# Two spiking layers of a macaron block: spike counts in PSUM, two PSUM banks shared by products and transpositions, normalisation on ScalarE

## The chip, the cores and the metric

The kernel runs on one core of a Trainium2 chip. The time is the device time of one execution in microseconds (us). The kernel before takes 3605.1 us (median of 3 runs, 3604.43 to 3607.89).

The engines are called by the profile's names: PE (TensorE, matrix products; PEld is its weight load), DVE (VectorE), ACT (ScalarE), POOL (GpSimd) and SP (SyncE, which issues most DMAs). SBUF is the working memory of 128 partitions, PSUM the accumulator memory that PE writes into, here 8 banks of 512 f32 per partition.

## The reference, cut to what matters

The input is one sequence of 4096 rows of 256 features. Six stages each add to it: a mixture of experts, a linear attention, the experts again, a spiking layer, a softmax attention, and the spiking layer again. The change touches the two spiking layers alone, which share one function. For a normalised x they compute

```
h = square(relu(x @ W_fc.T))          # 1024 hidden features
y = h @ W_proj.T
mem = 0
5 times:  reset = mem > 1
          mem   = 0.9 * mem + y - reset
          spike = mem > 1
x = x + 0.5 * (sum of spikes) / 5
```

Each comparison turns a value into 0 or 1, so the products are made nearly exact: every operand of a product is kept as a rounded first part and a second part (the rest), and three products of parts are added.

## The kernel before, in words

All 4096 rows stay in SBUF as 32 tiles of 128 rows (`core_x`). A spiking layer works in 9 groups: seven of 4 tiles and two of 2 tiles. `FT` is 8: the hidden features come in 8 pieces of 128, called f below.

Every engine runs its own program, written out in the function, and engines meet at semaphores. Nothing is reordered: an engine that waits holds back all that is behind the wait.

PE, for each piece f of a group: one `up` (6 matmuls of 512 columns, for the piece two ahead), then in four of the pieces the `transposes` of one tile of the next group, then `down` (12 matmuls into `yp`, which holds the group's y and has two copies). The products go by turns into three banks `hp0` to `hp2`, the transposed tiles all into a fourth bank `trp`. `up(g, 0)` waits until all second parts of group g's x are there, `down(g, f)` until POOL has made the second part of h, and `down(g, 0)` until DVE has read `yp` for group g - 2 for the last time.

ACT, for each piece: `squares` (relu out of PSUM, then the square twice: as f32 `h` and rounded as `h1`), then `turned_out`, which rounds a transposed tile into `x1`. At a group's head it copies y out of `yp` (`copy_y`).

POOL, for each piece: the subtraction h - h1 (`rest(g, f)`). Once per group it raises the variances of four tiles to the power -0.5. In the first spiking layer it also issues the indirect DMAs (`gather`) which fetch, for each tile, the two rows of the experts' output that belong to each token (`late` in the code); both DMAs of a tile were issued behind every other piece.

DVE: the neuron chain of a group is 14 instructions over all its rows, each waiting for the one before: one comparison (L868, the first spike count), four times decay, reset, count (L871, L875, L880), and one addition to x (L886). Between the steps of the chain of group g - 1 stand, for one tile k at a time: the second part of transposed tile k of group g + 1 (`rest`, L854), the normalisation of tile k of group g + 2 (`normalise`, L99), and in the first layer `arrive` for tile k of group g + 3 (L823 and L826 weigh and add the gathered rows to x, L829 takes the statistics). `EARLY = (3, 4, 6, 7)` says behind how many steps these stand. Seven small instructions on 128x4 follow (`part_var`), and then the remaining steps.

The numbered layers in the order of the program are stage 3 (first spiking layer, with gathers) and stage 5 (second, without).

## Time and profile before

| | |
|---|---|
| device time, median of 3 | 3605.1 us |
| device time of the profiled execution | 3605.64 us |
| its span, first to last instruction | 3603.6 us |
| first spiking layer, first instruction of POOL to last addition to x | 1284 to 1583 us |
| second spiking layer, first statistics to last addition to x | 3365.6 to 3600.4 us |
| starts of the neuron chains, first layer | 1357.5, 1393.1, 1428.4, 1463.5, 1498.6, 1522.6, 1543.0, 1562.2, 1572.9 |
| starts of the neuron chains, second layer | 3406.4, 3433.8, 3459.6, 3486.6, 3513.7, 3540.2, 3560.7, 3579.8, 3590.6 |

A row of a timeline gives the start of an instruction in us from the span's start, how long it took, the engine, its line, the tiles it writes and reads, and in brackets how long the engine was idle before it and what ended that. A start-to-start distance is the cost of an instruction in a row of others. A neuron chain starts with L868.

### The profile page before, as it was taken

The numbers are of one execution on the slowest core, as the hardware profiler recorded it, in microseconds if no ns is written. First come the engines' busy times: TensorE is split into PE (matmuls) and PEld (weight loads), VectorE is DVE, ScalarE is ACT, GpSimd is POOL, SyncE is SP. The second block draws the span as 40 slices with busy tenths as digits, with TensorE's granted clock in tenths as the row PEclk, the third lists the DMA queues.
The fourth block names the chain that finished last, engine by engine and source line by source line (L and its number), as shares of the span: only waits on it lengthen the run. The fifth ranks groups of instructions, "written<-read, shape, count | busy, mean of one in ns | idle before, by whom it ended". The sixth has DMA issues, their size and how long they took to land. (4 is left out here: it accounts for less than half of the span.)

```text
span 3603.6 us, 70800 instructions
## 1 busy us (share of the span) xinstructions
PE 3226.5 (90%) x25849; PEld 2115.9 (59%) x25849; DVE 2447.5 (68%) x3704; ACT 2022.0 (56%) x3991; POOL 1094.4 (30%) x1139
## 2 busy tenths in 40 slices
PE   4999969995999967875699999999999999999897
PEld 3899969994889856764233333333334333333786
DVE  6343456646343449883688888888788888883599
ACT  2355522222355534542177777777687777777564
POOL 1666543311756666532010101010101111010254
PEclk8999989996999979987599999999899999999998
DMA  5355420000255521014010101000000101000000
GB/s 204 117 173 176 152 61 28 25 4 13 94 176 173 174 86 33 15 69 152 20 32 3 31 6 28 11 24 15 16 24 12 28 8 31 2 2 5 24 18 30
DMA packets 122444, 206.71 MB, mean 57 GB/s; under 512 B 18544, under 2 KB 75888, under 8 KB 122096
## 3 DMA queue, kind: packets, MB, share of 16 engines
q1 hardware_dynamic: 109808, 168.53, 14.3%
q0 software_dynamic: 12288, 33.57, 2.9%
q8 instruction: 215, 3.52, 0.4%
q14 instruction: 133, 1.09, 0.1%
HBM read 127.58 MB, written 73.92 MB: 56 GB/s over the span
## 5 line engine op out<-in xcount | busy, mean ns | idle before, releaser
L2095 DVE TENSOR_REDUCE soft4h_top<-soft4h_ap 128x2 f32<-128x1024 f32 (+3 forms) x1152 | 1257.7, 1133 | 269.6 <-PE soft4h_ap L1916 180.8
L2053 ACT ACTIVATE soft4h_p<-soft4h_st 128x512 f32<-128x512 f32 (+3 forms) x2304 | 1175.3, 560 | 358.0 <-PE soft4h_st L1978 303.7
L1978 PE MATMUL soft4h_st<-soft4h_qs,soft4h_ks 50*128 50x512 f32 (+3 forms) x2304 | 787.6, 444 | 3.3 <-issue 3.3
L1916 PE MATMUL soft4h_ap<-soft4h_ks,soft4h_qs 48*128 48x512 f32 (+3 forms) x2304 | 711.7, 446 | 71.2 <-DMA soft4h_ks<-soft_qk_parts 41.6
L2002 PE MATMUL soft4h_op<-soft4h_p,soft4h_vh 128*17 128x256 f32 (+1 forms) x8704 | 713.9, 382 | 8.7 <-ACT soft4h_op_sb L2063 8.1
L1978 PEld LDWEIGHTS soft4h_st<-soft4h_qs,soft4h_ks 50*128 50x128 f32 x2304 | 338.0, 186 | 491.5 <-ACT soft4h_p L2053 392.3
L547 DVE TENSOR_TENSOR experts_h<-experts_h 128x512 fp32r<-128x512 f32 x248 | 211.7, 867 | 398.3 <-ACT experts_h L521 398.3
L1916 PEld LDWEIGHTS soft4h_ap<-soft4h_ks,soft4h_qs 48*128 48x128 f32 x2304 | 313.3, 190 | 143.6 <-DVE soft4h_top L2095 90.1
L468 PE MATMUL experts_yp<-moe_first,experts_h 128*128 128x256 f32 x1984 | 364.5, 282 | 0.0
L2002 PEld LDWEIGHTS soft4h_op<-soft4h_p,soft4h_vh 128*17 128x17 f32 x8704 | 151.5, 95 | 315.3 <-ACT soft4h_p L2053 152.2
L468 PEld LDWEIGHTS experts_yp<-moe_first,experts_h 128*128 128x128 f32 x1984 | 308.7, 188 | 0.7
L1883 POOL TENSOR_SCALAR_AFFINE_SELECT soft4h_p<-soft4h_p 128x256 f32<-128x256 f32 x256 | 103.7, 406 | 615.2 <-ACT soft4h_p L2053 614.6
L468 PE MATMUL experts_yp<-moe_second,experts_h 128*128 128x256 f32 x992 | 277.6, 280 | 0.0
L520 ACT ACTIVATE experts_h<-experts_hp 128x512 f32<-128x512 f32 x248 | 148.6, 599 | 187.9 <-PE experts_hp L461 187.9
L797 POOL TENSOR_TENSOR spikes_h<-spikes_h 128x512 fp32r<-128x512 f32 (+1 forms) x144 | 206.4, 1439 | 156.5 <-ACT spikes_h L738 152.3
L692 PE MATMUL spikes_yp<-spike_first,spikes_h 128*128 128x256 f32 x1024 | 224.9, 300 | 26.9 <-DVE spikes_leak L871 15.6
L461 PE MATMUL experts_hp<-experts_xb,moe_first 128*128 128x512 f32 x736 | 202.0, 396 | 4.0 <-DVE experts_xb L552 4.0
L692 PEld LDWEIGHTS spikes_yp<-spike_first,spikes_h 128*128 128x128 f32 x1024 | 177.4, 200 | 34.2 <-DVE spikes_leak L871 17.7
L1864 POOL TENSOR_TENSOR soft4h_neg_parts<-soft4h_neg,soft4h_zero 128x8 fp32r<-128x8 f32 x64 | 12.7, 198 | 602.8 <-DVE soft4h_neg L2099 602.8
L468 PEld LDWEIGHTS experts_yp<-moe_second,experts_h 128*128 128x128 f32 x992 | 186.8, 188 | 0.7
L429 POOL DMA_INDIRECT slots_x<-moe_xn,core_slot x128 | 127.0, 992 | 147.8 <-POOLq L31 109.4
L731 ACT ACTIVATE spikes_r<-spikes_hp 128x512 f32<-128x512 f32 (+1 forms) x144 | 78.9, 548 | 165.6 <-PE spikes_hp L678 164.3
(248 smaller groups left out, 5004.7 us busy)
## 6 DMA issues: line engine op xcount, KB each, us to landing
moe_raw<-in_up SPq DMA_DIRECT2D x48, 512.0 KB, 3.4
moe_raw<-in_dn SPq DMA_DIRECT2D x48, 512.0 KB, 6.1
experts_xr<-slots_x SPq DMA_DIRECT2D x46, 512.0 KB, 4.4
slots_y<-moe_xn SPq DMA_DIRECT2D x46, 512.0 KB
soft_qk_parts<-soft4p_parts SPq DMA_DIRECT2D x32, 512.0 KB, 2.9
soft4h_qs<-soft_qk_parts SPq DMA_DIRECT2D x384, 32.0 KB
slots_x<-route_blank SPq DMA_DIRECT2D x23, 512.0 KB, 14.9
soft4h_ks<-soft_qk_parts SPq DMA_DIRECT2D x128, 64.0 KB
```

Of the source, the lines that this page charges most:

```text
L429: pool.indirect_dma_start(slots_x[:, :], at, xn[:, t, :], None).then_inc(scattered, 16)
L461: mm = pe.matmul(hp[f][:, :], w[:, c * F + f * P:c * F + (f + 1) * P], v[c], start=(k == 0), stop=(k == 5))
L468: mm = pe.matmul(yp[t // 2][:, t % 2, :], a[:, f, t * P:(t + 1) * P], b[:, f * D:(f + 1) * D], start=(f == 0 and k == 0), stop=(f == FT - ...
L520: act.activation(h[:, f, :], hp[f][:, :], ACT.Silu)
L547: dve.tensor_tensor(h2[:, f, :], h[:, f, :], h1[:, f, :].bitcast(F32), ALU.subtract).then_inc(h_split, 1)
L692: mm = pe.matmul(yp[g % 2][:, t, :], a[:, f % HT, t * P:(t + 1) * P], b[:, f * D:(f + 1) * D], start=(f == 0 and k == 0 and t % 2 == 0), s ...
L797: pool.tensor_tensor(h2[:, n % HT, 0:cols], h[:, n % HT, 0:cols], h1[:, n % HT, 0:cols].bitcast(F32), ALU.subtract).then_inc(h_split, 1)
L1916: return pe.matmul(ap[slot][:, h, 0:width], qs[k][b:b + KA, t * P:(t + 1) * P], ks[k][b:b + KA, c * N:c * N + width], start=True, stop=c ! ...
L1978: pe.matmul(bank[h][:, lo:N], ks[k][b:b + KS, kt * P:(kt + 1) * P], qs[k][b:b + KS, g * N + lo:(g + 1) * N], start=True, stop=True).then_i ...
L2002: mm = pe.matmul(op[strip:strip + M, lo:HN], vh[k][:, kt, h, :], p[i % P_RING][:, h, qh * HN + lo:(qh + 1) * HN], start=(kt == 0), stop=(i ...
L2053: act.activation(p[i % P_RING][:, h, lo:N], st[(2 * i + h) % ST_RING][:, lo:N], ACT.Exp, scale=SCALE).then_inc(m["exp_done"], 1)
L2095: dve.reduce_max(top[g % 2][:, :, t % TG, c:c + 1], ap[slot][:, :, 0:width], AX_X).then_inc(m["a_free"], 1)
```

## The change

1. Banks. `hp0` to `hp2` and `trp` are replaced by `bank0` and `bank1`. `uses` lists products and transpositions in PE's order, and each takes the other bank than the one before it. A use waits for ACT to have emptied the bank two uses back: after the relu for a product, after the second copy for a transposition.
2. The spike counts `spk` move from SBUF into the two banks that this frees.
3. ACT copies a transposed tile twice: rounded into `x1`, and as f32 into a new SBUF tile `xt`. DVE then makes the second parts of a whole group in one subtraction from `xt` (128x1024), behind the seventh step of the neuron chain (`BEFORE_REST = 7`), where it had four of 128x256 straight out of PSUM.
4. The normalisation moves from DVE to ACT as `rstd * x + shift`, four tiles in one go behind the last piece of a group. POOL makes `shift = -mean * rstd` with one more 128x4 instruction behind the power.
5. The new rows (`part`: four `arrive` and the small instructions) stand as a block at the head of a group's DVE program, ahead of the chain, and one group later than before: group g + 2 where it was g + 3. POOL issues one indirect DMA behind every piece where it issued two behind every other.

```diff
-    HT, UT = 4, 3
+    HT, BANKS = 4, 2
...
-    RING = 8
-    EARLY = (3, 4, 6, 7)
+    RING = 2 * TT
+    BEFORE_REST = 7
...
-        y, mem, leak, spk = (s.sb(n, [P, TT, D]) for n in ("y", "mem", "leak", "spk"))
-        hp = [s.ps(f"hp{f}", [P, N]) for f in range(UT)]
-        trp = s.ps("trp", [P, N])
+        y, mem, leak = (s.sb(n, [P, TT, D]) for n in ("y", "mem", "leak"))
+        bank = [s.ps(f"bank{k}", [P, N]) for k in range(BANKS)]
         yp = [s.ps(f"yp{k}", [P, TT, D]) for k in range(2)]
+        spk = s.ps("spk", [P, TT, D])
...
+        uses = [("turn", t) for t in range(TT)] + [("up", 0), ("up", 1)]
+        for g in range(G):
+            for f in range(FT):
+                if f == 0:
+                    uses += [("up", g * FT + 2), ("up", g * FT + 3)]
+                elif 2 <= f and g * FT + f + 2 < G * FT:
+                    uses.append(("up", g * FT + f + 2))
+                if next_tile(g, f) is not None:
+                    uses.append(("turn", next_tile(g, f)))
+        place = {use: n for n, use in enumerate(uses)}
+
+        def wait_free(pe, use):
+
+            if place[use] >= BANKS:
+                kind, n = uses[place[use] - BANKS]
+                pe.wait_ge(relu_done if kind == "up" else xt_done, n + 1)
...
             def transposes(t):
                 pe.wait_ge(xn_ready, t + 1)
-                if t >= TT:
-                    pe.wait_ge(x2_done, t)
+                wait_free(pe, ("turn", t))
...
                 if f == 0:
-                    pe.wait_ge(x2_done, tile + tiles)
+                    pe.wait_ge(x2_done, g + 1)
...
-                if n >= UT:
-                    pe.wait_ge(act_done, n + 1 - UT)
+                wait_free(pe, ("up", n))
...
             def turned_out(t):
                 act.wait_ge(tr_done, t + 1)
-                act.activation(x1[:, :, columns(t)], turned(t).rearrange("p (c n) -> p c n", c=DC), ACT.Copy).then_inc(x1_done, 1)
+                new = turned(t).rearrange("p (c n) -> p c n", c=DC)
+                act.activation(x1[:, :, columns(t)], new, ACT.Copy).then_inc(x1_done, 1)
+                if t >= TT:
+                    act.wait_ge(x2_done, min(t // TT, G - 2) if t < T - TT // 2 else G - 2)
+                act.activation(xt[:, :, t % TT * P:(t % TT + 1) * P], new, ACT.Copy).then_inc(xt_done, 1)
+
+            def normalise(t):
+                if t < T:
+                    act.wait_ge(shift_done, t // TT + 1)
+                    if t >= TT:
+                        act.wait_ge(tr_done, t - TT + 1)
+                    act.activation(xn[:, t % TT, :], x[:, t, :], ACT.Identity, bias=shift[:, t:t + 1],
+                                   scale=rstd[:, t:t + 1]).then_inc(xn_ready, 1)
...
             cast(0)
+            for t in range(TT):
+                normalise(t)
             for t in range(TT):
                 turned_out(t)
...
                         squares(g, 2)
                         squares(g, 3)
+                        if g == 0:
+                            for t in range(TT, 2 * TT):
+                                normalise(t)
...
                     if next_tile(g, f) is not None:
                         turned_out(next_tile(g, f))
+                    if f == FT - 1:
+                        for t in range((g + 2) * TT, (g + 3) * TT):
+                            normalise(t)
...
-                    pool.tensor_tensor(ln["rstd"][:, at], var[:, at], half_neg[:, :], ALU.pow).then_inc(rstd_done, 1)
+                    pool.tensor_tensor(rstd[:, at], var[:, at], half_neg[:, :], ALU.pow).then_inc(rstd_done, 1)
+                    pool.wait_ge(rstd_done, q + 1)
+                    pool.tensor_tensor(shift[:, at], less_mean[:, at], rstd[:, at], ALU.mult).then_inc(shift_done, 1)
...
                     if g == 0:
-                        gather(2 * TT + f)
-                        if f == FT - 2:
-                            part_rstd(2)
+                        for k in range(2):
+                            gather(2 * TT + f, k)
                     else:
-                        if f == (2 if g == 1 else 0):
-                            part_rstd(g + 2)
-                        if f % 2 == 0:
-                            gather((g + 3) * TT + f // 2)
+                        gather((g + 3) * TT + f // 2, f % 2)
+                    if f == FT - 2:
+                        part_rstd(g + 2)
...
-            def rest(t):
-                dve.wait_ge(x1_done, t + 1)
-                at = columns(t)
-                dve.tensor_tensor(x2[:, :, at], turned(t).rearrange("p (c n) -> p c n", c=DC), x1[:, :, at].bitcast(F32),
-                                  ALU.subtract).then_inc(x2_done, 1)
...
+            def rest(g):
+                at, tiles = groups[g]
+                dve.wait_ge(xt_done, at + tiles)
...
+                dve.tensor_tensor(x2[:, :, cols], xt[:, :, own], x1[:, :, cols].bitcast(F32), ALU.subtract).then_inc(x2_done, 1)
...
             part(0)
-            for t in range(TT):
-                normalise(t)
             split(0)
-            for t in range(TT):
-                rest(t)
+            rest(0)
             split(1)
             part(1)
-            for t in range(TT, 2 * TT):
-                normalise(t)
             split(2)
             split(3)
-            for k in range(TT):
-                arrive(2 * TT + k)
-                rest(TT + k)
-            part_var(2)
-            for k in range(TT):
-                normalise(2 * TT + k)
-            part(3)
+            rest(1)
+            part(2)
             for g in range(1, G):
-                done = 0
-                for k in range(TT):
-                    neuron_steps(g - 1, done, EARLY[k])
-                    done = EARLY[k]
-                    if g + 1 < G and k < groups[g + 1][1]:
-                        rest(groups[g + 1][0] + k)
-                        normalise(groups[g + 1][0] + k + TT)
-                    if (g + 3) * TT < T:
-                        arrive((g + 3) * TT + k)
-                if (g + 3) * TT < T:
-                    part_var(g + 3)
-                neuron_steps(g - 1, done, L)
+                if (g + 2) * TT < T:
+                    part(g + 2)
+                neuron_steps(g - 1, 0, BEFORE_REST)
+                if g + 1 < G:
+                    rest(g + 1)
+                neuron_steps(g - 1, BEFORE_REST, L)
             neuron_steps(G - 1, 0, L)
```

DVE's program in the second layer, from the head of one group's chain, before:

```order
L868 TENSOR_SCALAR spikes_spk<-spikes_y 128x1024
L871 SCALAR_TENSOR_TENSOR spikes_leak<-spikes_y,spikes_yp 128x1024
L875 SCALAR_TENSOR_TENSOR spikes_mem<-spikes_y,spikes_leak 128x1024
L854 TENSOR_TENSOR spike_xT<-spikes_trp,spike_xT 128x2x128
L99 TENSOR_SCALAR spikes_xn<-core_x,spikes_ln_mean,spikes_ln_rstd 128x256
L829 BN_STATS spikes_ln_raw<-core_x 128x6
L880 SCALAR_TENSOR_TENSOR spikes_spk<-spikes_mem,spikes_spk 128x1024
L854 TENSOR_TENSOR spike_xT<-spikes_trp,spike_xT 128x2x128
L99 TENSOR_SCALAR spikes_xn<-core_x,spikes_ln_mean,spikes_ln_rstd 128x256
L829 BN_STATS spikes_ln_raw<-core_x 128x6
L871 SCALAR_TENSOR_TENSOR spikes_leak<-spikes_mem,spikes_yp 128x1024
```

The same place now (lines are those of the changed kernel; L903 is the first count, L906 decay, L910 reset, L915 count, L895 the second parts):

```order
L868 BN_STATS spikes_ln_raw<-core_x 128x6 x4
...
L903 TENSOR_SCALAR spikes_spk<-spikes_y 128x1024
L906 SCALAR_TENSOR_TENSOR spikes_leak<-spikes_y,spikes_yp 128x1024
L910 SCALAR_TENSOR_TENSOR spikes_mem<-spikes_y,spikes_leak 128x1024
L915 SCALAR_TENSOR_TENSOR spikes_spk<-spikes_mem,spikes_spk 128x1024
L906 SCALAR_TENSOR_TENSOR spikes_leak<-spikes_mem,spikes_yp 128x1024
L910 SCALAR_TENSOR_TENSOR spikes_mem<-spikes_mem,spikes_leak 128x1024
L915 SCALAR_TENSOR_TENSOR spikes_spk<-spikes_mem,spikes_spk 128x1024
L895 TENSOR_TENSOR spike_xT<-spikes_xt,spike_xT 128x2x512
L906 SCALAR_TENSOR_TENSOR spikes_leak<-spikes_mem,spikes_yp 128x1024
```

The statistics moved ahead of the chain, the four normalisations are gone from DVE, and the four small subtractions became one behind the seventh step.

ACT's program in the second layer around the head of a group, before:

```order
L738 ACTIVATE spikes_h<-spikes_r 128x512
L745 ACTIVATE spikes_y<-spikes_yp 128x1024
L731 ACTIVATE spikes_r<-spikes_hp 128x512
L735 ACTIVATE spikes_h<-spikes_r 128x512
L738 ACTIVATE spikes_h<-spikes_r 128x512
L731 ACTIVATE spikes_r<-spikes_hp 128x512
L735 ACTIVATE spikes_h<-spikes_r 128x512
L738 ACTIVATE spikes_h<-spikes_r 128x512
L723 ACTIVATE spike_xT<-spikes_trp 128x2x128
```

The same place now (L753 is the normalisation, L776 the copy of y, L746 the new copy `xt`):

```order
L769 ACTIVATE spikes_h<-spikes_r 128x512
L753 ACTIVATE spikes_xn<-core_x,spikes_ln_shift,spikes_ln_rstd 128x256 x4
L776 ACTIVATE spikes_y<-spikes_yp 128x1024
L762 ACTIVATE spikes_r<-spikes_bank 128x512
L766 ACTIVATE spikes_h<-spikes_r 128x512
L769 ACTIVATE spikes_h<-spikes_r 128x512
L762 ACTIVATE spikes_r<-spikes_bank 128x512
L766 ACTIVATE spikes_h<-spikes_r 128x512
L769 ACTIVATE spikes_h<-spikes_r 128x512
L743 ACTIVATE spike_xT<-spikes_bank 128x2x128
L746 ACTIVATE spikes_xt<-spikes_bank 128x2x128
```

Four normalisations now stand ahead of the copy of y, and each transposed tile has a second copy before ACT turns to the next product.

## Rows read from the trace of the kernel before

**Rows 1.** Busy time by stretch, first spiking layer: engines' busy us (x instructions), PEclk, DMA, GB/s.
```profile
1393.10:1428.39 35.29, 27.35 (x151) 24.65 (x152) 29.78 (x41) 15.13 (x28) 22.15 (x18) 0.85 0.10 30
1498.60:1522.55 23.95, 22.97 (x147) 20.46 (x147) 22.54 (x22) 14.63 (x27) 10.30 (x7) 1.00 0.00 1
```

**Rows 2.** The same view, second spiking layer, two stretches.
```profile
3486.64:3513.72 27.08, 25.16 (x154) 22.43 (x153) 25.16 (x33) 15.99 (x30) 13.69 (x10) 0.94 0.06 20
3560.66:3579.83 19.17, 17.09 (x139) 16.45 (x138) 18.76 (x17) 13.28 (x38) 13.10 (x12) 1.00 0.08 28
```

**Rows 3.** Timeline of DVE, first layer: start, us, line, operation [idle <-releaser].
```profile
1357.52 0.69 DVE L868 TENSOR_SCALAR spikes_spk<-spikes_y 128x1024 f32<-128x1024 f32 x1
...
1400.98 0.48 DVE L823 SCALAR_TENSOR_TENSOR spikes_y_in<-spikes_y_in,core_share,core_x 128x256 f32<-128x256 f32 x1
...
1402.02 0.43 DVE L829 BATCH_NORM_STATS2 spikes_ln_raw<-core_x 128x6 f32<-128x256 f32 x1
1402.36 1.20 DVE L871 SCALAR_TENSOR_TENSOR spikes_leak<-spikes_mem,spikes_yp 128x1024 f32<-128x1024 f32 x1
...
1414.63 1.16 DVE L823 SCALAR_TENSOR_TENSOR spikes_y_in<-spikes_y_in,core_share,core_x 128x256 f32<-128x256 f32 x1 [4.09 <-DMA spikes_y_in<-slots_y,core_slot]
...
1416.81 0.17 DVE L835 TENSOR_TENSOR spikes_ln_tmp<-spikes_ln_raw 128x4 f32<-128x4 f32 x1
...
1417.59 1.22 DVE L871 SCALAR_TENSOR_TENSOR spikes_leak<-spikes_mem,spikes_yp 128x1024 f32<-128x1024 f32 x1
```

**Rows 4.** Timeline of POOL, first layer.
```profile
1405.29 1.29 POOL L797 TENSOR_TENSOR spikes_h<-spikes_h 128x512 fp32r<-128x512 f32 x1 [7.07 <-ACT spikes_h L738]
...
1411.80 0.94 POOL L783 DMA_INDIRECT spikes_y_in<-slots_y,core_slot  x1 [0.30 <-issue]
```

**Rows 5.** Timeline of DVE, second layer, chain of one group.
```profile
3508.97 1.23 DVE L875 SCALAR_TENSOR_TENSOR spikes_mem<-spikes_mem,spikes_leak 128x1024 f32<-128x1024 f32 x1
3510.23 2.20 DVE L880 SCALAR_TENSOR_TENSOR spikes_spk<-spikes_mem,spikes_spk 128x1024 f32<-128x1024 f32 x1
```

**Rows 6.** Instructions on tile mem: duration ns min/median/max, starts, forms.
```profile
L880 DVE SCALAR_TENSOR_TENSOR spikes_spk<-spikes_mem,spikes_spk x72: 691/1224/2312, 1365.6 to 3599.0; 128x1024 f32<-128x1024 f32 x56, 128x512 f32<-128x512 f32 x16
L871 DVE SCALAR_TENSOR_TENSOR spikes_leak<-spikes_mem,spikes_yp x54: 686/1210/1223, 1369.8 to 3597.5; 128x1024 f32<-128x1024 f32 x42, 128x512 f32<-128x512 f32 x12
```

**Rows 7.** Timeline of PE, second layer, three tiles' transposes and products.
```profile
3491.30 0.41 PE L659 MATMUL spikes_trp<-core_ident,spikes_xn 128*128 128x128 f32 x2 [1.92 <-DVE spike_xT L854]
...
3493.70 1.91 PE L678 MATMUL spikes_hp<-spike_xT,spike_first 128*128 128x512 f32 x4
...
3497.56 1.09 PE L678 MATMUL spikes_hp<-spike_xT,spike_first 128*128 128x512 f32 x4
...
3500.60 1.09 PE L678 MATMUL spikes_hp<-spike_xT,spike_first 128*128 128x512 f32 x4
...
3503.43 1.09 PE L678 MATMUL spikes_hp<-spike_xT,spike_first 128*128 128x512 f32 x4
```

**Rows 8.** Groups of ACT by shape: xcount | busy us, mean ns | idle, releaser.
```profile
L520 ACT ACTIVATE experts_h<-experts_hp 128x512 f32<-128x512 f32 x248 | 148.6, 599 | 187.9 <-PE experts_hp L461 187.9
L735 ACT ACTIVATE spikes_h<-spikes_r 128x256 f32<-128x256 f32 x32 | 13.4, 419 | 1.0
L1225 ACT ACTIVATE lin_kf<-lin_qkp,lin_bk 128x512 f32<-128x512 f32 x32 | 22.1, 690 | 24.5 <-PE lin_qkp L1087 24.5
```

**Rows 9.** Timeline of ACT, second layer.
```profile
3513.51 0.62 ACT L738 ACTIVATE spikes_h<-spikes_r 128x512 fp32r<-128x512 f32 x1
3514.03 0.37 ACT L723 ACTIVATE spike_xT<-spikes_trp 128x256 fp32r<-128x256 f32 x1
```

**Rows 10.** Timeline of PE, second layer, its head and group 1's first product.
```profile
3373.70 2.07 PE L678 MATMUL spikes_hp<-spike_xT,spike_first 128*128 128x512 f32 x4 [2.18 <-DVE spike_xT L854]
...
3398.09 1.20 PE L678 MATMUL spikes_hp<-spike_xT,spike_first 128*128 128x512 f32 x4 [0.95 <-DVE spike_xT L854]
```

**Rows 11.** Timeline of POOL, second layer, the power for tiles 8 to 11.
```profile
3398.89 1.01 POOL L789 TENSOR_TENSOR spikes_ln_rstd<-spikes_ln_var,spikes_half_neg 128x4 f32<-128x4 f32 x1 [3.24 <-DVE spikes_ln_var L844]
```

40 lines of the change are left out of this document (20 added, 20 removed).

## The prediction

> **What bounds the kernel now.** I read the busy times by stretch first, for the stretches between two starts of a neuron chain (the table has all starts). In the first layer, groups 1 to 4 take 35.1 to 35.6 us each. Of the stretch shown, PE is busy 27 us, DVE 29.8 and POOL 22.2: no engine is full, so a ring of waits sets the pace [rows 1]. Where the gathers have ended, a group takes 23.95 us and the clock is granted in full [rows 1]. In the second layer a group takes 27.1 us, PE and DVE are both busy 25.2 of it, ACT 16 [rows 2].
>
> The timelines say what the rings are. First layer: DVE stood 4.09 us in the middle of a chain until a gathered row landed [rows 3]. POOL issues that gather behind piece 6 of the same group, and the steps behind it free `yp` for the next group's `down`. So the group's pace contains PE's way to piece 6, the DMA, the rest of the chain, and PE again. Second layer: PE stood 1.92 us at a transposition until DVE had read the one bank `trp` [rows 7], since that read (L854) stands behind three steps of a chain.
>
> **PE's floor.** A piece with a transposition takes 3.04 us (3497.56 to 3500.60), one without 2.83 (3500.60 to 3503.43) [rows 7]. A group has three of the first kind, three of the second, one with two products (2.83 + 1.4) and one without product but with a transposition (3.04 - 1.4): 9.1 + 8.5 + 4.2 + 1.6 = 23.4 us. After the pause of 1.92 us the product at 3493.70 took 1.91 where it takes 1.09 later [rows 7], the lower of the two clock levels (1.2 for 2.4 GHz). It and the `down` before it lost some 1.6 us. The 1.9 and the 1.6 make up nearly all of the 3.7 us between 23.4 and 27.1.
>
> **DVE's floor after the change.** A chain step costs 1.26 start to start (3508.97 to 3510.23) [rows 5]. The first count took 0.69 [rows 3]; with its output in PSUM no row shows it. Bounds are 0.69 and 1.23 (the next row of its size, [rows 5]). I take 1.2, since ops that touch PSUM in this chain take 1.21 [rows 6]. Chain: 13 x 1.26 + 1.2 = 17.5. The joined subtraction has the size of a step: 1.2. Statistics cost 0.34 each start to start (1402.02 to 1402.36), a whole `arrive` 1.38 (1400.98 to 1402.36), the seven small ones 0.8 to 0.9 (1416.81 to 1417.59, and waits) [rows 3]. Second layer: 17.5 + 1.2 + 1.4 + 0.9 = 21.0. First layer: 17.5 + 1.2 + 5.5 + 0.9 = 25.1.
>
> **Waits for POOL.** Counts read and write SBUF twice over and took 1.22 at the median but up to 2.31. The decay, which reads `yp` in PSUM, never took more than 1.22 in 54 [rows 6]. So an op with two SBUF operands is held while POOL works, and one with a PSUM operand is not. The count of 2.20 shows such a hold of 1.0 [rows 5]. In the second layer's group before, busy 25.2 less a floor of 21.2 (0.7 + 13 x 1.24, four each of 0.34, 0.33, 0.34) leaves 4.0 us over 14 exposed ops, 0.29 each. In the first layer's, 29.8 less 26.1 leaves 3.7 over 22, 0.17 each. After the change the exposed ones are four resets and the joined subtraction, in the first layer also eight weighings. I take 1.5 us in the second layer (5 x 0.29) and 3.0 in the first (13 x 0.23). Bounds are 0, and 5 or 13 times the 1.0 that was shown.
>
> The Trainium skill, "VectorE: DVE Perf Modes", section "The TRN2 errata — SBUF-src ops pay a fixed extra latency per instruction", gives VectorE 120 fixed cycles out of PSUM and 58 out of SBUF. An estimate by that page is 62 / 0.96 GHz = 65 ns more for each of five counts and additions, 0.3 us a chain, 5 us over both layers. The trace differs: 1.210 at the median with PSUM against 1.224 without [rows 6]. I add nothing.
>
> **ACT.** A second copy of a tile costs what L723 does, 0.37, less an overlap of 0.1 (3513.51 took 0.62 and the next began 0.52 later) [rows 9]: about 0.3. For the normalisation no row exists. A 128x256 from SBUF takes 0.42, and a bias by pointer added 0.09 to a 128x512 (690 against 599) [rows 8]. Two pointers make 0.60, about 0.5 start to start; bounds 0.4 and 0.7. ACT goes from 16.0 [rows 2] to 16.0 + 1.2 + 2.0 = 19.2 a group, below PE. But it now stands between PE and its two banks. With T for the start of PE's group: `squares(g, 1)` ends at T + 0.5, four normalisations at T + 2.5, the copy of y at T + 3.6. Two `squares` (1.7 each) end at T + 7.0, two copies at T + 7.7. PE wants that bank for the second transposition at T + 7.2. That costs 0.5 a group. Then ACT needs 2.4 per piece where PE needs 3.0, so it catches up. The fourth tile is copied at T + 16.3, the joined subtraction, with a hold, ends near T + 18.1, and PE wants `up(g + 1, 0)` at T + 18.3. Cost 0 to 0.5, taken 0.2. Group pace in the second layer: 23.4 + 0.7 = 24.1 us. DVE has 21.0 + 1.5 of work in it and fits. If ACT were slower by a fifth, the 0.5 would become 1.2.
>
> **POOL.** Per group 8 x 1.29 for h, 8 x (0.94 + 0.30) for gathers [rows 4], 1.0 for the power [rows 11], 0.2 for the new product, together 21.5: below 28. Its gathers are now spread and used one group later, so the 4 us wait on landing goes. What is late next is DVE itself.
>
> **Sum, first layer.** At its head 8 gathers and a wait of POOL cover the longer way to the first product. Group 0: the statistics of tiles 8 to 11 now stand behind the joined subtraction, and POOL's power, and the h behind it, wait for them. `down(0, 7)` ends some 4.5 us later, but DVE used to spend that time on tiles 12 to 15. The chain of group 0 starts at 1359.4, +1.9 (last gather 4.5 later, its wait partly covered). Then one idle 1.2 us, and four groups at 25.1 + 3.0 = 28.1, where 35.1 to 35.6 were: chain 4 starts at 1359.4 + 1.2 + 112.4 = 1473.0, before 1498.6. From there before took 24.0 and 20.5 to chain 6, now 20.4 and 19.5, since DVE runs behind PE. The last three chains take 39.2 against 39.7. End at 1552.1 for 1582.7: -30.6 us.
>
> **Sum, second layer.** Head: the first product starts at 3373.70 [rows 10]. Now ACT does cast, four normalisations (2.0), then pairs of copies through two banks, with 0.7 us per transposition in between, then one 1.2 us subtraction: about 3377.3, +3.6. Group 0: `up(1, 0)` ran at 3398.09 [rows 10]. ACT's four normalisations hold back PE's first two transpositions (1.2), the last second part comes 1.2 later (0.3 copy, 0.9 longer op), 0.4 is caught up: 3403.7. Power, product and h of piece 7 follow it (1.0 + 0.2 + 1.3 behind 2.3 of statistics), which costs 0.6 more: PE's group 1 starts at 3410.1 for 3403.84, +6.2. Groups 1 to 6: 5 x 24.1 + 22.6 = 143.1 where PE took 155.6: -12.5. Tail -0.3. Together -6.6 us.
>
> Total -37.2. The profiled execution took 3605.64, 2.0 more than its span and 0.5 more than the median, so its own time becomes 3568.4 and a median 3568. What a measurement of this kernel can tell from no change is about 0.2%, 7 us.
>
> **Rivals.**
> 1. *The banks eat the second layer's gain* (0.2). ACT's block of 5.6 us at a group's head makes PE stop long enough for its clock to fall, as after 1.92 us [rows 7]. For: only 0.5 us of slack. Against: the pause I work out is 0.5, not 1.9. Price 1.6 us for each of 7 groups in layer two: 11. Time 3579.
> 2. *The first layer stays in a ring* (0.15). The last gather of a group is issued behind piece 7, and the block of statistics stands ahead of the chain, so a late landing delays 14 steps. If half of the 4.1 us wait stays and the holds come to 0.4 each, a group takes 32: 4 x 3.9 = 16 less gain. Time 3584.
> 3. *Fewer holds than taken* (0.15). POOL and DVE fall into step, holds are near 0, PE's pauses too: first layer 26, second 23.5: 8 + 4 more. Time 3556.
> 4. *Slower* (0.05). POOL's h and gathers follow each other with hardly a gap, and a DVE op with two SBUF operands waits for a whole POOL op, and at times two. About 105 such ops lie on DVE's way in both layers. The gain of 37 is used up when the hold is 0.35 more than I took (0.6 us); at 0.75, time is 3568 + 105 x 0.5 = 3620. For: the single hold of 1.0. Against: means of 0.17 and 0.29, and in layer two PE gives cover of 1 us a group.
> 5. *Counts in PSUM are held all the same* (0.05): 5 more per group x 13 x 0.29 = 19, of which PE covers a third. Time 3581.
>
> The forecast has 0.4. **3568 us**, range 3550 to 3590 by the cases: 3556 less what smaller ACT prices give, 3584 plus the bounds of the head. Faster by over 0.2%: 0.94, no difference 0.02, slower 0.04.
>
> **What would show it.** Chain starts near 28 us apart in the first layer, 24 in the second. Counts at 1.22 with a maximum like the decay's; first count 1.2; resets still up to 2.3. No DVE wait for a landing above 1 us. PE's clock 1.00 over the second layer's groups; normalisations near 0.6. Wrong: starts over 31 us apart in the first layer, or PE waiting for ACT copies of `xt` over 1 us a group.

## The result, and the profile after

The changed kernel takes 3579.7 us (median of 5 runs) where the kernel before takes 3605.1: ratio 0.9924, 95% interval 0.991 to 0.9938. Measured again beside the experiments the ratio was 0.995 (0.9929 to 0.9971). The profiled executions took 3605.64 and 3579.29, 26.35 less. Nearly all of it lies in the two spiking layers. A layer's length is measured from the first statistics of a layer to the end of its last chain. The table gives lengths in us, the start of chain 0 from the layer's start, and the next four distances between chain starts:

| kernel | layer 1 | chain 0 starts at | groups 1 to 4 | layer 2 | chain 0 starts at | groups 1 to 4 |
|---|---|---|---|---|---|---|
| before | 288.6 | +63.3 | 35.6 35.3 35.1 35.1 | 234.8 | +40.8 | 27.4 25.7 27.1 27.1 |
| changed | 270.1 | +70.3 | 30.2 29.6 29.4 29.9 | 226.7 | +47.3 | 28.8 23.8 23.8 23.8 |
| changed, second profile | 270.3 | +70.1 | 30.2 29.6 29.5 30.0 | 226.7 | +47.7 | 28.4 23.8 23.8 23.8 |

The lengths of the layers repeat within 0.2 us, but the stages between them, which no edit touches, took 1782 to 1800 us over all profiles here. So where effects are a few us, the lengths are the finer measure, and the ratios are given beside them.

Busy time by stretch of the changed kernel, to be held against [rows 1, 2]. Columns after the length: PE, PEld, DVE, ACT, POOL busy us, granted clock, DMA share, GB/s.

```profile
1395.22:1424.82 29.60, 23.13 (x141) 20.39 (x140) 28.80 (x35) 17.20 (x34) 18.12 (x17) 0.88 0.11 32
3423.78:3447.54 23.76, 23.70 (x155) 21.08 (x154) 23.25 (x27) 18.83 (x38) 13.10 (x11) 1.00 0.07 23
```

In layer 1 DVE is busy 28.8 of 29.6 us, where it was 29.8 of 35.3: DVE is now the bound. In layer 2 PE and DVE are both full and the clock is 1.00, for 0.94. The waits of layer 1 over three groups (1395 to 1484; columns: us in total, times, longest) say the same: no landing is waited for by DVE, and PE waits for DVE.

```profile
ACT spikes_r L762 <- PE spikes_bank L697: 34.9, 15, 9.0
POOL spikes_h L837 <- ACT spikes_h L769: 27.4, 11, 7.5
PEld spikes_bank L697 <- DVE spike_xT L895: 15.4, 3, 6.6
PE spikes_bank L697 <- DVE spike_xT L895: 14.8, 3, 6.4
```

The instructions by tile (duration ns min/median/max), against [rows 6]: decay (L906), reset (L910), count (L915), normalisation on ACT (L753).

```profile
L906 DVE SCALAR_TENSOR_TENSOR spikes_leak<-spikes_mem,spikes_yp x54: 686/1220/1223, 1370.1 to 3571.5; 128x1024 f32<-128x1024 f32 x42, 128x512 f32<-128x512 f32 x12
L910 DVE SCALAR_TENSOR_TENSOR spikes_mem<-spikes_mem,spikes_leak x54: 691/1226/2350, 1371.3 to 3572.2; 128x1024 f32<-128x1024 f32 x42, 128x512 f32<-128x512 f32 x12
L915 DVE SCALAR_TENSOR_TENSOR spikes_spk<-spikes_mem,spikes_spk x72: 695/1228/1230, 1368.8 to 3573.0; 128x1024 f32<-128x1024 f32 x56, 128x512 f32<-128x512 f32 x16
L753 ACT ACTIVATE spikes_xn<-core_x,spikes_ln_shift,spikes_ln_rstd x64: 584/587/600, 1303.0 to 3512.7; 128x256 f32<-128x256 f32 x64
```

The count's maximum fell from 2312 to 1230 ns. The reset, whose operands are both in SBUF still, goes to 2350. And DVE's timeline in group 2 of layer 1, against [rows 3]:

```profile
1410.17 2.31 DVE L910 SCALAR_TENSOR_TENSOR spikes_mem<-spikes_mem,spikes_leak 128x1024 f32<-128x1024 f32 x1
...
1417.66 0.47 DVE L862 SCALAR_TENSOR_TENSOR spikes_y_in<-spikes_y_in,core_share,core_x 128x256 f32<-128x256 f32 x1
1418.16 1.40 DVE L865 SCALAR_TENSOR_TENSOR core_x<-spikes_y_in,core_share 128x256 f32<-128x256 f32 x1
...
1419.94 2.08 DVE L862 SCALAR_TENSOR_TENSOR spikes_y_in<-spikes_y_in,core_share,core_x 128x256 f32<-128x256 f32 x1
...
1423.04 1.17 DVE L874 TENSOR_TENSOR spikes_ln_tmp<-spikes_ln_raw 128x4 f32<-128x4 f32 x1
1424.12 0.16 DVE L875 TENSOR_TENSOR spikes_ln_tmp<-spikes_ln_raw 128x4 f32<-128x4 f32 x1
```

The wait of 4.09 us on a landing is gone. In its place four instructions are stretched: by 1.1, 0.9, 1.6 and 1.0 us, 4.6 together. Even one on 128x4 is held for 1.0. I call such a stretching a hold.

The holds of a group can be summed from DVE's timeline: the duration of each instruction less the usual one of its line and shape (the shortest tenth). In us a group, mean of the three stretches behind the start of chain 1:

| kernel, layer | pace | all holds | counts, first count, addition | normalisations | resets | weighings | second parts | on 128x4 |
|---|---|---|---|---|---|---|---|---|
| before, 1 | 35.2 | 5.4 | 1.6 | 1.0 | 2.1 | 0.6 | 0 | 0 |
| changed, 1 | 29.6 | 4.9 | 0 | on ACT | 1.1 | 1.6 | 0.4 | 1.6 |
| before, 2 | 26.6 | 4.3 | 2.8 | 1.1 | 0.3 | none | 0 | 0 |
| changed, 2 | 23.8 | 3.1 | 0 | on ACT | 1.1 | none | 0 | 2.0 |

So the holds did not go in layer 1: the change took 2.6 us of them off counts and normalisations, and 2.1 came back at other instructions, 1.6 of it at the small ones.

### The profile page after: what moved, and what is told of

Its sections match the earlier page's. It is cut to its first block and busy times, and to the rows that moved or that the text cites. A ratio compares the mean times of both kernels' runs of the same rounds, so it can differ in the third digit from the quotient of the medians.

```text
span 3577.6 us, 70894 instructions
## 1 busy us (share of the span) xinstructions
PE 3223.1 (90%) x25849; PEld 2112.4 (59%) x25849; DVE 2411.9 (67%) x3594; ACT 2067.1 (58%) x4119; POOL 1074.3 (30%) x1155
## 3 DMA queue, kind: packets, MB, share of 16 engines
q14 instruction: 133, 1.09, 0.1%
## 5 line engine op out<-in xcount | busy, mean ns | idle before, releaser
L711 PE MATMUL spikes_yp<-spike_first,spikes_h 128*128 128x256 f32 x1024 | 217.4, 293 | 10.3 <-POOL spikes_h L837 10.3
L837 POOL TENSOR_TENSOR spikes_h<-spikes_h 128x512 fp32r<-128x512 f32 (+1 forms) x144 | 177.7, 1235 | 153.5 <-ACT spikes_h L769 142.9
L697 PE MATMUL spikes_bank<-spike_xT,spike_first 128*128 128x512 f32 (+1 forms) x576 | 154.9, 393 | 32.8 <-DVE spike_xT L895 32.7
```

Of the source, the lines that this page charges most:

```text
L697: mm = pe.matmul(bank_of(("up", n))[:, 0:tiles * P], w[:, at:at + P], v[:, c, cols], start=(k == 0), stop=(k == 5))
L711: mm = pe.matmul(yp[g % 2][:, t, :], a[:, f % HT, t * P:(t + 1) * P], b[:, f * D:(f + 1) * D], start=(f == 0 and k == 0 and t % 2 == 0), s ...
L837: pool.tensor_tensor(h2[:, n % HT, 0:cols], h[:, n % HT, 0:cols], h1[:, n % HT, 0:cols].bitcast(F32), ALU.subtract).then_inc(h_split, 1)
```

## Experiments

Lengths of the layers, as above, and the ratio to the kernel before.

| run | layer 1 | layer 2 | both, against changed | ratio (95%) |
|---|---|---|---|---|
| before | 288.6 | 234.8 | +26.6 | |
| changed | 270.1 | 226.7 | | 0.9924 (0.991 to 0.9938) |
| changed again | 270.3 | 226.7 | +0.2 | 0.995 (0.9929 to 0.9971) |
| short h | 239.1 | 224.7 | -33.0 | 0.9834 (0.979 to 0.9879) |
| counts in SBUF | 279.0 | 234.7 | +17.0 | 0.9971 (0.9956 to 0.9985) |
| four banks | 280.3 | 230.0 | +13.5 | 0.9955 (0.9935 to 0.9976) |
| old place | 275.1 | 226.6 | +5.0 | 0.9952 (0.9935 to 0.9968) |
| normalise on DVE | 273.1 | 224.2 | +0.5 | 0.9945 (0.9926 to 0.9964) |
| new place alone | 286.7 | 239.7 | +29.6 | 1.0 (0.9988 to 1.0012) |
| the same, short h | 252.1 | 216.6 | -28.1 | 0.9842 (0.9796 to 0.9888) |
| part first | 264.7 | 226.9 | -5.2 | 0.9909 (0.9873 to 0.9945) |
| statistics on POOL | 268.3 | 230.1 | +1.6 | 0.9939 (0.9918 to 0.996) |
| both of these | 263.3 | 230.0 | -3.5 | 0.9927 (0.9911 to 0.9944) |
| best | 263.7 | 226.3 | -6.8 | 0.9917 (0.9887 to 0.9948) |

**1. How much are the holds, and what holds?**
```
-  pool.tensor_tensor(h2[:, n % HT, 0:cols], h[...0:cols], h1[...0:cols], ALU.subtract)
+  pool.tensor_tensor(h2[:, n % HT, 0:8], h[...0:8], h1[...0:8], ALU.subtract)
```


> The changed kernel, with POOL's h subtraction cut to 8 of its 512 columns and the third product of down reading h1 in place of h2 (so the second part of h is left out of the result); all gathers, powers and waits stay. Theory (the 1.3 us h subtraction is what holds DVE's two-SBUF instructions): first layer's pace from 29.7 to 26 to 27 us, resets all at 1.22, small statistics at 0.17; second layer from 23.8 to 23.0; group 0 of the first layer is POOL-bound at 3.7 a piece and gets about 1 us a piece shorter, 8 us; total -25 to -30 us, 3552. Rival (the gathers' descriptor writing holds DVE): the first layer's pace stays at 29 or more, with instructions of 1.4 to 1.7 us still in it, second layer's falls; total -12, 3567.

Groups 2 to 4 of layer 1 took 24.9 us each. The stretch of one, and three instructions in it of the kinds that were stretched:

```profile
1387.50:1412.42 24.92, 24.34 (x158) 21.58 (x158) 24.13 (x35) 19.33 (x40) 12.74 (x18) 1.00 0.16 46
```
```profile
1402.38 1.23 DVE L910 SCALAR_TENSOR_TENSOR spikes_mem<-spikes_mem,spikes_leak 128x1024 f32<-128x1024 f32 x1
...
1410.15 0.47 DVE L862 SCALAR_TENSOR_TENSOR spikes_y_in<-spikes_y_in,core_share,core_x 128x256 f32<-128x256 f32 x1
...
1411.64 0.17 DVE L874 TENSOR_TENSOR spikes_ln_tmp<-spikes_ln_raw 128x4 f32<-128x4 f32 x1
```
The third product of `down` reads h1, so the result lacks the second part of h. DVE is full in it and nothing is stretched, although POOL issued all its gathers: the rival (gathers hold DVE) falls, h is what holds. DVE's floor, 25.1 in the prediction, is 24.9. The holds are 29.8 - 24.9, 4.9 us a group, as summed from the rows above. They are not all of the 31 us that layer 1 got shorter: chain 0 starts at +58.6 for +70.3, since POOL's shorter pieces also shorten group 0. Layer 2 hardly moved: PE alone wants 23.6 there.

**2. Counts.**
```
-  spk = s.ps("spk", [P, TT, D])
+  spk = s.sb("spk", [P, TT, D])
```


> The changed kernel with the counts' tile spk back in SBUF, all else as changed. Theory (an instruction of DVE with both operands in SBUF is held while POOL works, one with a PSUM operand is not): the first count goes back to 0.69 us (-0.5 a chain), but four counts and the addition to x are exposed again, 5 x 0.17 to 0.29 = 0.9 to 1.5 us a chain; DVE sets the pace of both layers now, so a group takes 0.4 to 1.0 us longer in both, 29.7 to about 30.4 and 23.8 to about 24.5, total +9 us, 3588. Maximum of the count back at 2.3. Rival A (PSUM protects nothing, the counts just fell beside idle POOL time): -0.5 x 14 = -7, 3572. Rival B (holds follow each other, 0.6 each): +2.5 a group, 3611.

Both layers are 8 to 9 us longer, 17 in all, nearly twice the 9 expected; the first ratio of the changed kernel lies clear of this one's interval, the second overlaps it. Held again in this kernel:

```profile
L915 DVE SCALAR_TENSOR_TENSOR spikes_spk<-spikes_mem,spikes_spk x72: 691/1225/2353, 1367.1 to 3587.2; 128x1024 f32<-128x1024 f32 x56, 128x512 f32<-128x512 f32 x16
L921 DVE SCALAR_TENSOR_TENSOR core_x<-spikes_spk,core_x x18: 691/1226/2200, 1382.9 to 3588.0; 128x1024 f32<-128x1024 f32 x14, 128x512 f32<-128x512 f32 x4
```
So the count's place is the largest single part of the gain that an undoing showed. (The joined subtraction from `xt` was not undone by itself.)

**3. Banks.**
```
-  HT, BANKS = 4, 2      (with spk in SBUF, as in 2)
+  HT, BANKS = 4, 4
```


> As the kernel with counts in SBUF, and the two PSUM banks that this sets free are given to the ring of products and transpositions (BANKS = 4), as many as before the change had. To be compared with the kernel with counts in SBUF. Theory (two banks cost next to nothing, since the changed kernel's trace shows PE waiting 2 us in three groups for ACT's copies): 0 to -3 us against counts in SBUF. Rival (the banks eat gain, in that PE's pauses lower its clock): -8 to -11 us, most of it in the second layer.

Against counts in SBUF: layer 1 +1.3, layer 2 -4.8, of which 3.2 lie at its head (chain 0 at +45.4 for +48.6). The groups take 24.65 us there and 24.7 with two banks. The rival, a fallen clock in each group, did not occur: with two banks the stretch of layer 2 above has the clock granted in full. By the ratios alone the two can't be told apart.

**4. The place of the new rows, undone.**
```
-  part(g + 2)                                   (head of the group)
+  behind steps 3, 4, 6, 7: arrive((g + 3) * TT + k); then part_var(g + 3)
```


> The changed kernel with one part undone: DVE's new rows again stand between the steps of a chain (behind steps 3, 4, 6 and 7, the small statistics behind the last) and belong to group g + 3, so they are used in the group that gathers them. POOL's program is the changed one. Theory (the first layer's ring of 35 us before was gather, landing, rest of the chain, yp, down, gather): the wait on a landing comes back, 4 us or more, since the last gather of a group now stands behind piece 7; first layer 34 to 36 us a group for 29.7, second layer as changed; total +22 us, 3601. Rival (DVE was late for its own work before, the place did not matter): no wait on a landing above 1 us, pace 29.7, total 0, 3579.

The wait on a landing came back, as in this row of DVE, but a group took 31.1 us in the mean, not 34 to 36:

```profile
1446.69 2.06 DVE L895 TENSOR_TENSOR spike_xT<-spikes_xt,spike_xT 128x1024 fp32r<-128x1024 f32 x1
1451.35 0.48 DVE L862 SCALAR_TENSOR_TENSOR spikes_y_in<-spikes_y_in,core_share,core_x 128x256 f32<-128x256 f32 x1 [2.61 <-DMA spikes_y_in<-slots_y,core_slot]
```
5 us, a quarter of what I expected. My explanation, not tested: PE had been waiting for DVE, so its way to the last gather was not in the ring any more.

**5. The same part, done alone on the kernel before.**
```
+  if (g + 2) * TT < T: part(g + 2)              (head of the group)
-  if (g + 3) * TT < T: arrive((g + 3) * TT + k) (between the steps)
-  if f == (2 if g == 1 else 0): part_rstd(g + 2)
-  if f % 2 == 0: gather((g + 3) * TT + f // 2)
+  if f == 2: part_rstd(g + 2)
+  gather((g + 3) * TT + f // 2, (f % 2,))
```


> The kernel before with one part of the change done alone: the new rows stand as a block at a group's head, for group g + 2, POOL issues one indirect DMA behind every piece, and the power for group g + 2 stands behind piece 2 of group g. Counts in SBUF, four banks, normalisations and per-tile second parts on DVE stay. Taking this part out of the changed kernel cost only 5 us of the first layer's length (275.1 for 270.1). Theory: in the kernel before, where DVE's chain was longer, the ring was shut and the same part is worth more: DVE's own sum is 26.1 + about 5.5 of holds, so the first layer goes from 35.3 to about 32 a group, its length from 288.6 to about 275, second layer unchanged within 1; ratio 0.996. Rival (the place is worth 1.3 us a group in any surroundings): length 283, ratio 0.9985. Rival, slower (POOL's power behind piece 2 waits for the variance and holds h back): length 290 or more.

No gain. Layer 1 is 1.9 us shorter, layer 2 4.9 longer. The stretch of one group, four of DVE's rows in it, and the normalisation by tile:

```profile
1428.80:1463.40 34.60, 25.07 (x152) 22.58 (x152) 33.08 (x42) 16.02 (x29) 25.82 (x18) 0.85 0.11 31
```
```profile
1434.28 2.08 DVE L99 TENSOR_SCALAR spikes_xn<-core_x,spikes_ln_mean,spikes_ln_rstd 128x256 f32<-128x256 f32 x1
...
1445.99 2.21 DVE L879 SCALAR_TENSOR_TENSOR spikes_spk<-spikes_mem,spikes_spk 128x1024 f32<-128x1024 f32 x1
...
1452.75 2.20 DVE L885 SCALAR_TENSOR_TENSOR core_x<-spikes_spk,core_x 128x1024 f32<-128x1024 f32 x1
...
1455.38 2.03 DVE L825 SCALAR_TENSOR_TENSOR core_x<-spikes_y_in,core_share 128x256 f32<-128x256 f32 x1
```
```profile
L99 DVE TENSOR_SCALAR spikes_xn<-core_x,spikes_ln_mean,spikes_ln_rstd x64: 396/880/2077, 1302.6 to 3541.7; 128x256 f32<-128x256 f32 x64
```
DVE does not wait for a landing in these groups, yet it is busy 33.1 us where its instructions, not held, take 24.8. The 4.1 us of wait went and the holds grew from 5.4 to 7.8 us a group, 3.7 of them at normalisations. My theory of this run fell. The part also has a price of its own: the block of new rows now stands ahead of DVE's reads of `trp`, and PE waits for these (three groups, 1393 to 1498; first line the kernel before, second this one):

```profile
PE spikes_trp L659 <- DVE spike_xT L854: 15.1, 3, 5.7
```
```profile
PE spikes_trp L659 <- DVE spike_xT L853: 27.9, 3, 9.3
```
In layer 2, 4.9 us longer, DVE is no busier (25.3 us a group for 25.2), but PE waits 3.0 us a group at `trp`, where it waited 1.9.

**6. That kernel with h cut short.**
```
   (edit 5)
-  pool.tensor_tensor(h2[:, n % HT, 0:cols], ...)
+  pool.tensor_tensor(h2[:, n % HT, 0:8], ...)
```


> The kernel before with the new rows moved to the group's head (as in the run before_place), and POOL's h subtraction cut to 8 of 512 columns, with h1 read in place of h2 (the second part of h is left out). What it is to tell: why the moved rows alone brought 2 us where I expected 13. In before_place no landing was waited for any more, but DVE was busy 33.1 of 34.6 us where its instructions would sum to 26: resets, counts and the normalisations on DVE (0.88 to 2.08 us for 0.40) were stretched. Theory: the wait became holds; without them a group of the first layer takes 26 to 28 us, PE's clock back near 1.00, length 288.6 to about 240 to 250. Rival (the ring through trp, the read of each bank behind chain steps, holds the pace whatever DVE's instructions last): still over 31 us a group, with PE waiting over 5 us a group for L853.

Between the two: groups of 30.3 to 30.6 us and a length of 252.1. With nothing stretched (L99 has a maximum of 453 ns), there is a second ring behind the holds. The waits in 1393 to 1498, three groups:

```profile
DVE spike_xT L853 <- ACT spike_xT L723: 16.0, 8, 3.5
...
PE spikes_trp L659 <- DVE spike_xT L853: 12.7, 3, 4.2
```
PE waits 4.2 us a group for DVE's read of `trp`, and DVE for ACT's copy. In the changed kernel no transposition waits for DVE (the waits above): PE needs only ACT's copies there. So three limits lay close above each other: the landing (35.2 us a group), the holds (34.1 with the landing gone) and the ring through `trp` (30.5 with the holds gone too). The last was seen only with the block of new rows ahead of the reads of `trp`, which lengthens it; how long it was in the kernel before is not shown.

**7. Normalisation back on DVE.**
```
+  dve.tensor_scalar(xn[:, t % TT, :], x[:, t, :], rstd[:, t:t + 1], shift[:, t:t + 1], ALU.mult, ALU.add)
```


> The changed kernel with one part undone: the four normalisations of a group stand on DVE again, as multiply and add with the same shift, behind the joined subtraction; ACT has none. Theory (DVE sets both paces now; a normalisation has one SBUF operand and is not held): +1.3 us a group, first layer 29.7 to 31.0, second 23.8 to 25.1; at the heads ACT's copies come 1 to 2 us earlier, which gives back 3; total +12 us, 3591. Rival (ACT's block of normalisations at a group's head costs PE what it gives DVE): 0, 3579, with PE's pauses for bank smaller by what DVE gets.

+3.0 us in layer 1, -2.5 in layer 2, where chain 0 starts 3.0 earlier: ACT is the busy engine at the head. By the lengths this part is worth 0.5 us; theory and rival are both partly right. The theory's premise was wrong: the normalisations were held, up to 2.27 us for 0.41. In the three groups behind chain 1 of layer 1 DVE has 1.3 us more work and 1.2 less in holds (3.7 for 4.9), and the pace is the same (29.7 for 29.6); the 3 us came before. The ratio's interval overlaps both changed ones.

**8. Group 0.**
```
-  rest(1)
   part(2)
+  rest(1)
```


> The changed kernel with one block moved in group 0: DVE takes the arrival and statistics of tiles 8 to 11 ahead of the joined subtraction of tiles 4 to 7 instead of behind it. In the changed kernel's trace DVE stands 22 us ahead of that subtraction in the first layer and 15 in the second, and POOL, h piece 7 and down behind it wait 4.3 us for the variance. Theory: the 5.9 us of statistics go into that idle time, h piece 7 and the last gather move up by 5.5 us, chain 0 of the first layer starts at 1359.5 for 1365.0; second layer 2 us; total -7.5 us, 3572. Rival (POOL's gathers of group 0 are what sets the start, and their order is not changed): the start moves by 1 to 2 us only, total -3, 3576. Rival, slower: the landing of tile 11 is late, the subtraction behind it too, and PE starts group 1 later: +3, 3582.

Layer 1 is 5.4 us shorter, as expected: chain 0 starts 6.7 us earlier, and 1.8 of it is lost in the next stretch. Layer 2 is not (+0.3): there POOL waited 5.7 us for the variance in the changed kernel, but PE only 0.35 for the h behind it.

**9. Small statistics on POOL.** 
```
   def part(q):
       for t in range(q * TT, (q + 1) * TT): arrive(t)
-      part_var(q)                               (DVE, 7 instructions)
   def part_rstd(q):
+      part_var(q)                               (POOL, 8 instructions)
-      pool.wait_ge(var_done, q + 1)
+      pool.wait_ge(ln_step, 8 * q + 8)
```


> The changed kernel with the seven small instructions on 128x4 (mean, variance) taken from DVE and put on POOL right ahead of the power, as eight POOL instructions. With h cut short the first layer's pace was 24.9 us against 29.7, so holds are worth 4.8 us a group, and in the changed kernel two or three of the small ones with two SBUF operands are held in each group, about 1.1 us each. Theory: DVE is rid of 0.9 us of work and 2.3 of holds, first layer's pace to about 26.8, second layer from 23.8 to PE's 23.6; POOL needs 1 us more ahead of h piece 7, which is on the path in group 0 only; total -14 us, 3565. Rival (what is held is a matter of phase: other instructions take the holds over): only the 0.9 us of work goes, first layer 28.8, total -5, 3574. Rival, slower (POOL's small instructions wait for DVE in their turn and take over 0.5 each; h piece 7 comes late and PE waits in every group): +5, 3584.

A miss. Layer 1 gains 1.8 us (28.3 a group), layer 2 loses 3.5. In layer 1 the first rival came true: the small instructions' 1.6 us of holds are gone, but the weighings are now held 3.3 us a group for 1.6, and all holds fell only from 4.9 to 4.5. In layer 2 POOL is held in its turn, in two of the eight small instructions:

```profile
3441.85 1.30 POOL L854 TENSOR_TENSOR spikes_h<-spikes_h 128x512 fp32r<-128x512 f32 x1 [1.73 <-ACT spikes_h L769]
3443.11 1.18 POOL L827 TENSOR_TENSOR spikes_ln_tmp<-spikes_ln_raw 128x4 f32<-128x4 f32 x1
...
3445.46 1.22 POOL L835 TENSOR_TENSOR spikes_ln_tmp<-spikes_ln_tmp 128x4 f32<-128x4 f32 x1
...
3448.30 4.77 POOL L854 TENSOR_TENSOR spikes_h<-spikes_h 128x512 fp32r<-128x512 f32 x3
```
The next h ends 6.4 us after the one before, where the pieces of PE are 3 apart, and PE, which has no slack there, takes 24.64 us a group for 23.76. The slower rival holds in layer 2.

**10. Both edits together.**
```
   (edit 8)  part(2); rest(1)
   (edit 9)  part_var on POOL
```


> Both edits together: arrival and statistics of tiles 8 to 11 ahead of the joined subtraction of tiles 4 to 7, and the small instructions on POOL. Theory: -5.5 us (measured in the first layer for the first edit) and -14 for the second: 3560, a ratio to the kernel before of 0.9875. By the rival that the holds move on: -10, 3569, ratio 0.990.

Layer 1 263.3, layer 2 230.0: the sum of what 8 and 9 measured, to within 0.5 us in each layer, and not of my forecast for 9.

**11. Best.** Edit 8, edit 9 for the first layer only, and at the head (with DVE's `rest(0)` ahead of its `split(0)`):
```
+  for t in range(TT): normalise(t)
+  for t in range(TT): turned_out(t)
   cast(0)
```


> The changed kernel with three edits. (1) Arrival and statistics of tiles 8 to 11 ahead of the joined subtraction of tiles 4 to 7: -5.4 us in the first layer, as measured alone. (2) The small instructions on POOL in the first layer only, since there they brought 1.4 to 1.8 us and in the second cost 3.5 (POOL came late with h and PE waited). (3) At the head ACT normalises and copies tiles 0 to 3 ahead of the first cast, and DVE makes their second part ahead of the first split: in the second layer ACT stood 7.8 us for the weights with the normalisations behind it. First product 2.5 us earlier there, 0 in the first layer. Together the first layer 270.1 to 263.3, the second 226.7 to 224.0: -9.5 us against the changed kernel, ratio to before 0.990. Rival (the head of the second layer is set by the casts of the other weights, as chain 0 did not move when the part was moved there): (3) brings 0.5: -7.5.

The first two edits gave 6.4 us in layer 1. The third moved the first product of layer 2 up by 1.6 us from the layer's start, but chain 0 stands where it was (+47.3). PE and the stretches (columns as above) from there:

```profile
3382.05 1.19 PE L697 MATMUL spikes_bank<-spike_xT,spike_first 128*128 128x512 f32 x4 [2.66 <-DVE spike_xT L915]
```
```profile
3382.00:3385.00 3.00, 2.95 (x12) 2.60 (x13) 2.11 (x11) 0.96 (x2) 0.00 (x0) 0.71 0.00 0
3385.00:3388.00 3.00, 3.00 (x16) 2.71 (x14) 0.00 (x0) 0.79 (x2) 1.28 (x1) 0.72 0.00 0
```
The first product of group 1 came 1.5 us earlier than in the changed kernel, PE waited 2.66 us before it (2.04 there), the clock fell to 0.71 for 6 us (there it stayed at 1.00), and the gain was gone. The length of the pause does not explain the fall. At the same place PE paused 2.66 us in run 8, and the clock stayed at 1.00; in the changed kernel's second profile (run 12) it paused 2.04 us and the clock fell all the same. In that profile, too, the product came earlier than in the first one, by 1.2 us without any edit, and chain 0 did not:

```profile
3394.00:3397.00 3.00, 3.00 (x15) 2.85 (x14) 2.90 (x11) 1.75 (x3) 2.15 (x3) 0.52 0.00 0
```
Its median of 3575.2 us stands against 3590.4 for the changed kernel beside it, with intervals of the ratios that overlap; the 6.8 us rest on the lengths of one profile each.

**12. The changed kernel again.**


> The changed kernel itself, unaltered, beside the others on the same chip, so that they can be compared with it directly. Lengths of the two layers as in its first profile within 1 us: 270.1 and 226.7, with the joint time of all other stages free to differ by several us, as it did between the other runs (1782 to 1800 us between the layers).

The lengths repeat; the time outside the layers was 7.7 us more, in stages that no edit touches.

## Why the prediction was right, and where it was too large

Direction, bound and place were right: 3579.7 us against 3568, in the range, a gain of 25.4 us for 37. By its steps:

- **DVE's floor** of 25.1 us in layer 1: 24.9 (run 1). **Counts** at 1.23 us with no hold, first count 1.22, as said; but the 0.69 of the kernel before was the lucky case, it took 1.64 to 1.67 in 9 of its 14 groups of four tiles. **ACT's normalisation** 0.60: 0.587.
- **Layer 2's pace** of 24.1: 23.8. Rivals 1 and 5 fall with it (runs 2 and 3). **Layer 2's head:** first product of group 1 at +5.6 us by the prediction, +5.6 in the trace. Layer 2 as a whole -8.2 for -6.6.
- **Holds in layer 1, the term that was mis-sized:** 3.0 us taken, 4.9 measured, a pace of 29.8 for 28.1. The step that fails is the list of what can be held. The 13 instructions in it were held 3.1 us a group for the 3.0 taken (weighings 1.6, resets 1.1, second parts 0.4); the small statistics, which it leaves out, were held 1.6. In layer 2 the same: the five listed 1.1 for 1.5 taken, the small ones 2.0, but there PE sets the pace and covers it.
- The price per instruction came out right by luck. For layer 1 it was read as 0.17 from 3.7 us of holds; the rows of the kernel before give 5.0 in that stretch, 2.1 of it at the first count and the normalisations, which have one SBUF operand and which the reading left free. The 26.1 taken off has start-to-start costs in it, with the gaps between instructions, and the busy time of 29.8 has no gaps; without them it is 24.8. For layer 2 the terms given for the floor sum to 20.9, not 21.2. And run 5 shows that such a mean need not carry over: when 4.1 us of idle time went, the holds grew by 2.4.
- **Group 0 of layer 1, the other one:** chain 0 starts 7.0 us later, not 1.9. I had counted the variance and the last gather, which wait behind the joined subtraction, as mostly covered; they were not. Run 8, by that order alone, starts chain 0 6.7 us earlier.
- From layer 1 30.6 us were expected and 18.4 came. Of the 12.2 between them, 5.1 lie before chain 0, 5.5 in the next four stretches (119.1 for 113.6, with the 1.2 us of idle time that the sum adds once), and 1.6 behind chain 4.
- **Rivals 2 to 4:** the ring did not stay in layer 1 (DVE waited 2.74 us for a landing once, in group 0), the holds did not vanish, and rival 4 needs 0.35 us more per instruction than I took: they were held 0.24 each for 0.23.
- **"The 4 us wait on landing goes"** was right as a fact and wrong as a price. Undone in the changed kernel it costs 5 us (run 4), alone in the old one it brings nothing (run 5).
- The Trainium skill's figure ("VectorE: DVE Perf Modes", section "The TRN2 errata — SBUF-src ops pay a fixed extra latency per instruction") would have made counts in PSUM 65 ns longer each. They take 1228 ns at the median in PSUM and 1225 in SBUF (run 2): the measurement does not show it.

That the holds are a matter of phase, so that those taken from one instruction partly come back at another, was seen in the sums and in run 9, not taken apart: why a reset is held in one group and not in the next stays open. Undone by themselves, the counts' place is worth 17.0 us of the 26.6 in the two layers, the place of the new rows 5.0, the normalisation 0.5. What ACT's second copy and the joined subtraction are worth was not tested alone.

## What to carry to other kernels

When a timeline shows one wait in a ring, look for what stands just below it before pricing its removal: here landing, holds and a bank's reader lay within 5 us a group, and the part of the change that was done alone uncovered the next and paid nothing. Price contention between two engines over every instruction that can be held, the small ones too: a hold costs an instruction of 0.16 us as much as one of 1.2. Sum the holds of a whole group, not those of the instruction that was moved, since part of them moves on to others. Put the operand that is read most often where the other engine can't hold it. And a head start at one engine gains nothing by itself: in run 11 the first product of layer 2 came 1.6 us earlier and the chain behind it did not.

## What the runs showed of the hardware that was not expected

- POOL's 128x512 subtraction holds DVE, its gathers' issue alone does not (run 1: eight gathers a group, nothing stretched). In the changed kernel a hold costs 1.1 us in a reset: the one of 2.31 us began at 1410.17, beside POOL's subtraction of 1410.11 to 1411.39, and ended 1.09 behind it. In the kernel before a reset took 3.23 beside two subtractions in a row. One row does not fit: an instruction on 128x4, 0.16 us when free, took 1.90, and began 0.57 us before the subtraction, beside a gather's issue. POOL is held too: h 1.30, up to 2.36, in run 5, and the issue of a gather, 0.96, took 1.77 in the changed kernel when it began at 1411.55 beside that reset.

```profile
1452.34 1.90 DVE L883 TENSOR_TENSOR spikes_ln_var<-spikes_ln_tmp 128x4 f32<-128x4 f32 x1
```
```profile
1451.94 0.96 POOL L821 DMA_INDIRECT spikes_y_in<-slots_y,core_slot  x1 [0.16 <-issue]
1452.91 1.30 POOL L837 TENSOR_TENSOR spikes_h<-spikes_h 128x512 fp32r<-128x512 f32 x1
```
- One SBUF operand is no protection for a fast instruction: a normalisation of 128x256 on DVE took 397 ns at the least and 3321 at the most in the kernel before, and the first count 0.69 in one group [rows 3] and 1.64 in another; with POOL's subtraction cut short (run 6) no normalisation took over 0.45. The first count into PSUM (1.22), the decay (1223 at most) and the statistics (406 to 429 ns) were never held in the changed kernel. The Trainium skill, "SBUF — State Buffer", section "Who interferes with whom", says the same: VectorE contends with GpSimd with two SBUF inputs or in a mode that uses both of its ports for one input, and of the latter it says that whoever comes second waits for the whole instruction. The trace agrees, by these numbers; I had read only the first half out of the rows. By it, moving the normalisations to ACT and the first count to PSUM are protections of their own.
- At one place, the first product of group 1 in layer 2, PE's clock fell behind a pause of 2.66 us in run 11 (0.71 for 6 us) and behind 2.04 in run 12 (0.52 for 3 us), and stayed at 1.00 behind 2.66 in run 8 and behind 2.04 in the changed kernel's first profile. What decides it stays open.
